# Graph attention: every low half on VectorE, and the graph stored by column blocks and tile pairs

**Trace summary.** The page is one execution under the profiler, slowest core; times in us unless marked ns, Lnnn a source line. Parts: engine busy times, 40 slices in busy tenths (PEclk is TensorE's granted clock), DMA queues, the critical chain, the costliest instruction groups (busy, mean ns, idle before and its releaser), DMA issues. The chain is left out here.

```text
span 1486.4 us, 18384 instructions; the slowest of 8 cores (1477.0 to 1486.4 us)
## 1 busy us (share of the span) xinstructions
PE 1268.6 (85%) x6545; PEld 903.4 (61%) x6545; DVE 1022.2 (69%) x1933; ACT 612.0 (41%) x929; POOL 462.1 (31%) x388
## 2 busy tenths in 40 slices
PE   4789888998799857886889999889789999989973
PEld 1234335887566536856889998875555554655543
DVE  2456565665498554648999999755658868798743
ACT  2234436322233321235766766626323344423432
POOL 0000004200000342346655756420013456435541
PEclk9899999999799856996999999999769999999985
DMA  9999999420400000008999999710000000000000
GB/s 280 314 336 345 341 340 324 140 71 17 126 1 0 1 0 1 18 1 129 177 158 155 152 148 161 123 54 1 10 1 1 1 1 1 2 1 0 2 1 12
DMA packets 57291, 146.54 MB, mean 99 GB/s; under 512 B 8169, under 2 KB 22024, under 8 KB 50545
## 3 DMA queue, kind: packets, MB, share of 16 engines
q1 hardware_dynamic: 32449, 101.06, 21.1%
q0 software_dynamic: 24752, 44.31, 18.3%
HBM read 144.93 MB, written 0.43 MB: 98 GB/s over the span
## 5 line engine op out<-in xcount | busy, mean ns | idle before, releaser
L353 PE MATMUL gc_acc<-gc_cols,gc_xs 128*128 128x512 f32 x416 | 193.0, 620 | 50.0 <-DVE gc_xs L421 39.3
L1403 PE MATMUL ga_acc<-h_hi,ga_e_lo 128*128 128x258 f32 (+1 forms) x676 | 200.6, 297 | 30.7 <-DVE X L1344 17.1
L2200 POOL TENSOR_TENSOR X<-X 128x624 f32<-128x624 f32 (+12 forms) x124 | 161.2, 1300 | 170.3 <-ACT X L2349 169.4
L1405 PE MATMUL ga_acc<-h_hi,ga_e_hi 128*128 128x258 f32 (+1 forms) x676 | 198.0, 293 | 0.0
L1404 PE MATMUL ga_acc<-h_lo,ga_e_hi 128*128 128x258 f32 (+1 forms) x676 | 197.9, 293 | 0.0
L1332 DVE SCALAR_TENSOR_TENSOR ga_ring<-ga_ab,f 128x512 f32<-128x512 f32 (+1 forms) x182 | 177.2, 1026 | 3.2 <-ACT ga_ab L1275 3.2
L353 PEld LDWEIGHTS gc_acc<-gc_cols,gc_xs 128*128 128x128 f32 x416 | 80.5, 198 | 161.7 <-issue 149.6
L2349 ACT ACTIVATE X<-at_psR 128x832 f32<-128x832 f32 (+6 forms) x132 | 97.4, 738 | 144.4 <-PE at_psR L2291 71.5
L1403 PEld LDWEIGHTS ga_acc<-h_hi,ga_e_lo 128*128 128x128 f32 (+1 forms) x676 | 134.9, 200 | 34.5 <-DVE X L1344 18.1
L1255 POOL DMA_DIRECT2D ga_ring<-in_adjT x91 | 111.7, 1302 | 114.3 <-DVE ga_ring L1332 106.1
L1404 PEld LDWEIGHTS ga_acc<-h_lo,ga_e_hi 128*128 128x128 f32 (+1 forms) x676 | 135.0, 200 | 0.0
(11 more groups left out here) (353 smaller groups left out, 2439.1 us busy)
## 6 DMA issues: line engine op xcount, KB each, us to landing
gc_rows<-in_adj SPq DMA_DIRECT2D x26, 1664.0 KB, 15.9
ga_ring<-in_adjT POOLq DMA_DIRECT2D x78, 512.0 KB, 6.6
gc_cols<-in_adjT SPq DMA_DIRECT2D x26, 1024.0 KB, 18.5
gc_ring<-in_adjT SPq DMA_DIRECT2D x26, 512.0 KB, 13.1
gc_ring<-in_adjT SPq DMA_DIRECT2D x13, 256.0 KB, 2.9
ga_ring<-in_adjT POOLq DMA_DIRECT2D x13, 256.0 KB, 6.1
hy_win<-in_in_wT SPq DMA_DIRECT2D x1, 2336.0 KB
X<-in_x SPq DMA_DIRECT2D x1, 1408.0 KB
```

The lines of the kernel that those rows point to most:

```text
L353: ins = pe.matmul(acc[:, b, c, :], xs[:, t, c * P:(c + 1) * P], cols[:, t % COLS, b * BLK:(b + 1) * BLK], start=(t == 0), stop=(t == NT - 1))
L1403: pe.matmul(to, lo, h_hi[0:r, 2 * k + j, :], start=(k + j == 0), stop=False)
L1405: ins = pe.matmul(to, hi, h_hi[0:r, 2 * k + j, :], start=False, stop=last)
L2200: eng.tensor_tensor(to, to, got, ALU.add).then_inc(done, 1)
```

**Timings so far.**

| | before |
|---|---|
| measured time, median of 3 | 1491.63 us (1491.17 to 1505.05) |
| span of the profiled execution, slowest core | 1486.4 us |
| spans of the 8 cores | 1477.0 to 1486.4 us |
| busy: TensorE, VectorE, ScalarE, GpSimd | 1268.6, 1022.2, 612.0, 462.1 us |
| L1228, low halves on VectorE | 61, 76.9 us busy |
| L1228, low halves on GpSimd | 30, 82.7 us busy |
| L1332, shifts on VectorE | 182, 177.2 us busy |
| L1255, accumulating DMAs issued on GpSimd | 91; of 512 KB: 6.6 us from issue to landing |

**Computes.**

```python
def _L1_gnn_ref(nodes, adj_bias_mat, weight, conv_weight1, conv_weight2, bias):
    h = nodes @ weight
    f1 = h @ conv_weight1
    f2 = h @ conv_weight2
    logits = f1 + f2.T
    coefs = jax.nn.softmax(jax.nn.leaky_relu(logits, negative_slope=NEG_SLOPE) + adj_bias_mat, axis=-1)
    vals = coefs @ h + bias
    return vals

# --- layer 0 (adj_ffn) ---
x = x + _L0_gnn_ref(_layernorm(x, axis=-1), adj, L0_gnn_W, L0_gnn_b)
x = x + _L0_ffn_ref(...)
# --- layer 1 (adj_ffn) ---
x = x + _L1_gnn_ref(_layernorm(x, axis=-1), adj, L1_gnn_weight, L1_gnn_conv_weight1, L1_gnn_conv_weight2, L1_gnn_bias)
x = x + _L1_ffn_ref(...)
```

**Change tried.** GpSimd no longer subtracts: `low` is now done by VectorE for every step, with one semaphore in place of two. The graph comes in two more inputs, `adj_blocks` for the six full blocks and `adj_tail` for the short one, in which the two tiles of a pair lie side by side for each partition. The ring buffer holds a pair's columns side by side as well, so that one DMA takes 4,096 contiguous bytes for each partition (2,048 in the short block) where it took twice 2,048 (1,024).

```diff
@@ -1175,7 +1175,7 @@
 ROW_TILES = [(b, s) for b in range(len(GAT_BLOCKS)) for s in range(GAT_BLOCKS[b][1] // P)]
 
 
-def stage_gat(nc, X, mv3, amax, h_hi, h_lo, f1, f2_top, f28, f20, ident, ones, own, io, adjT):
+def stage_gat(nc, X, mv3, amax, h_hi, h_lo, f1, f2_top, f28, f20, ident, ones, own, io, adj_blocks, adj_tail):
 
 
 
@@ -1188,11 +1188,11 @@
     STEPS = NBK * PAIRS
     AHEAD = 8
     BANKS = 7
-    HALVES, POOL_EVERY, FINISH = 4, 3, 2
+    HALVES, FINISH = 4, 2
     ROW_OF = {x: i for i, x in enumerate(ROW_TILES)}
     with ExitStack() as ctx:
         m = Mem(nc, ctx)
-        ring = m.sb("ga_ring", [P, PAIRS, 2, BLK])
+        ring = m.sb("ga_ring", [P, PAIRS, 2 * BLK])
         e_hi = m.sb("ga_e_hi", [P, HALVES, 2, BLK], F32R)
         e_lo = m.sb("ga_e_lo", [P, HALVES, 2, BLK], F32R)
         ab = m.sb("ga_ab", [P, 2, 2, BLK])
@@ -1208,30 +1208,18 @@
         chain = m.sem("ga_chain")
         spread_done, col_ready, ab_ready = m.sem("ga_spread_done"), m.sem("ga_col_ready"), m.sem("ga_ab_ready")
         shifted, exp_ready, pair_used = m.sem("ga_shifted"), m.sem("ga_exp_ready"), m.sem("ga_pair_used")
-        hi_ready, lo_dve, lo_pool = m.sem("ga_hi_ready"), m.sem("ga_lo_dve"), m.sem("ga_lo_pool")
+        hi_ready, lo_ready = m.sem("ga_hi_ready"), m.sem("ga_lo_ready")
         acc_full, rs_ready, acc_read = m.sem("ga_acc_full"), m.sem("ga_rs_ready"), m.sem("ga_acc_read")
-        srcT = adjT.rearrange("(k j p) i -> p k j i", p=P, j=2)
+
+        def pair_of_block(b, k):
+            src = adj_blocks[b - 1, k] if b else adj_tail[k]
+            return src.rearrange("p j i -> p (j i)")
 
         def subs(b):
             return BLOCKS[b][1] // P
 
-        def on_pool(n):
-            return n % POOL_EVERY == POOL_EVERY - 1
-
-        def low(eng, n):
-
-            b, k = divmod(n, PAIRS)
-            w = BLOCKS[b][1]
-            eng.wait_ge(hi_ready, n + 1)
-            if n >= HALVES:
-                eng.wait_ge(pair_used, n - HALVES + 1)
-            eng.tensor_tensor(e_lo[:, n % HALVES, :, 0:w], ring[:, k, :, 0:w], e_hi[:, n % HALVES, :, 0:w].bitcast(F32),
-                              ALU.subtract).then_inc(lo_pool if on_pool(n) else lo_dve, 1)
-
-        def wait_low(eng, n):
-
-            there = sum(on_pool(i) == on_pool(n) for i in range(n + 1))
-            eng.wait_ge(lo_pool if on_pool(n) else lo_dve, there)
+        def pair_in_ring(k, w):
+            return ring[:, k, 0:2 * w].rearrange("p (j i) -> p j i", j=2)
 
         def bank(b, s):
             return ROW_OF[b, s] % BANKS
@@ -1250,18 +1238,14 @@
                 def add_weights(n):
 
                     b, k = divmod(n, PAIRS)
-                    c0, w = BLOCKS[b]
                     pool.wait_ge(shifted, n + 1)
-                    pool.dma_start(ring[:, k, :, 0:w], srcT[:, k, :, c0:c0 + w],
+                    pool.dma_start(pair_in_ring(k, BLOCKS[b][1]).rearrange("p j i -> p (j i)"), pair_of_block(b, k),
                                    accum_op=ALU.add).then_inc(pair_added[k], 16)
 
                 for n in range(AHEAD):
                     add_weights(n)
-                for n in range(STEPS):
-                    if on_pool(n):
-                        low(pool, n)
-                    if n + AHEAD < STEPS:
-                        add_weights(n + AHEAD)
+                for n in range(AHEAD, STEPS):
+                    add_weights(n)
 
             @block.scalar
             def _(act):
@@ -1282,13 +1266,13 @@
                     w = BLOCKS[b][1]
                     act.wait_ge(pair_added[k], (b + 1) * 16)
                     for j in range(2):
-                        ins = act.activation(ring[:, k, j, 0:w], ring[:, k, j, 0:w], ACT.Exp,
+                        ins = act.activation(pair_in_ring(k, w)[:, j, :], pair_in_ring(k, w)[:, j, :], ACT.Exp,
                                              bias=f20[:, 2 * k + j:2 * k + j + 1])
                     ins.then_inc(exp_ready, 1)
                     act.wait_ge(exp_ready, n + 1)
                     if n >= HALVES:
                         act.wait_ge(pair_used, n - HALVES + 1)
-                    act.activation(e_hi[:, n % HALVES, :, 0:w], ring[:, k, :, 0:w], ACT.Copy).then_inc(hi_ready, 1)
+                    act.activation(e_hi[:, n % HALVES, :, 0:w], pair_in_ring(k, w), ACT.Copy).then_inc(hi_ready, 1)
                     if k in (9, 12) and b + 2 < NBK:
                         rows_of_block(b + 2, (k - 9) // 3)
 
@@ -1326,12 +1310,22 @@
                     if k == 0:
                         dve.wait_ge(ab_ready, 2 * b + 2)
                     if b:
-                        wait_low(dve, n - PAIRS)
+                        dve.wait_ge(lo_ready, n - PAIRS + 1)
                     for j in range(2):
                         t = 2 * k + j
-                        ins = dve.scalar_tensor_tensor(ring[:, k, j, 0:w], ab[:, b % 2, 0, 0:w], f28[:, t:t + 1],
+                        ins = dve.scalar_tensor_tensor(pair_in_ring(k, w)[:, j, :], ab[:, b % 2, 0, 0:w], f28[:, t:t + 1],
                                                        ab[:, b % 2, 1, 0:w], ALU.add, ALU.max)
                     ins.then_inc(shifted, 1)
+
+                def low(n):
+
+                    b, k = divmod(n, PAIRS)
+                    w = BLOCKS[b][1]
+                    dve.wait_ge(hi_ready, n + 1)
+                    if n >= HALVES:
+                        dve.wait_ge(pair_used, n - HALVES + 1)
+                    dve.tensor_tensor(e_lo[:, n % HALVES, :, 0:w], pair_in_ring(k, w),
+                                      e_hi[:, n % HALVES, :, 0:w].bitcast(F32), ALU.subtract).then_inc(lo_ready, 1)
 
                 def finish(b):
 
@@ -1362,8 +1356,7 @@
                     shift(n)
                 for n in range(STEPS):
                     b, k = divmod(n, PAIRS)
-                    if not on_pool(n):
-                        low(dve, n)
+                    low(n)
                     if n + AHEAD < STEPS:
                         shift(n + AHEAD)
                     if k == 5 and b + 2 < NBK:
@@ -1390,7 +1383,7 @@
                         spread(b, z)
                 for n in range(STEPS):
                     b, k = divmod(n, PAIRS)
-                    wait_low(pe, n)
+                    pe.wait_ge(lo_ready, n + 1)
                     for j in range(2):
                         last = k == PAIRS - 1 and j == 1
                         r = LAST if last else P
@@ -2515,7 +2508,8 @@
             ones = mg.sb("ones", [P, P])
             stage_gat_prepare(nc, X, mv, h_hi, h_lo, f1, f2_top, f28, f20, ident, ones, io["gat_w"], io["gat_wT"],
                               io["gat_conv"], io["gat_b"])
-            stage_gat(nc, X, mv, amax, h_hi, h_lo, f1, f2_top, f28, f20, ident, ones, own, io, io["adjT"])
+            stage_gat(nc, X, mv, amax, h_hi, h_lo, f1, f2_top, f28, f20, ident, ones, own, io,
+                      io["adj_blocks"], io["adj_tail"])
         hn = m.sb("hn", [P, NQB, DM])
         xo = m.sb("xo", [P, NQB, DM])
         hn_mv = m.sb("hn_mv", [P, NQB, NH, 2])
@@ -2569,10 +2563,14 @@
         fgate2[n // 2, r * D:(r + 1) * D, r * NH:(r + 1) * NH] = a[f1 + "fgate_w"][:, n * D:(n + 1) * D].T
     centering = np.stack([np.eye(P) - np.kron(np.eye(2), np.full((D, D), 1.0 / D))] * DC).astype(np.float32)
     hl_b = a[f1 + "hl_b"].reshape(-1)
+    adjT = np.pad(adj.T, ((0, pad), (0, pad)))
+    pairs = adjT.reshape(NT // 2, 2, P, NP).transpose(0, 2, 1, 3)
     return {
+        "adj_blocks": np.stack([pairs[:, :, :, b * BLK:(b + 1) * BLK] for b in range(NB)]),
+        "adj_tail": pairs[:, :, :, NB * BLK:],
         "x": a["x"],
         "adj": np.pad(adj, ((0, pad), (0, pad))),
-        "adjT": np.pad(adj.T, ((0, pad), (0, pad))),
+        "adjT": adjT,
         "gcn_wT": a[l0 + "W"].T, "gcn_b": a[l0 + "b"],
         "w_x": a[f0 + "W_x"], "w_sliceT": a[f0 + "W_slice"].T, "b_x": a[f0 + "b_x"].reshape(H, PH).T,
         "b_slice": a[f0 + "b_slice"], "temp": a[f0 + "temperature"].reshape(H),
```

**After the run.** The edit saved 2.7% of the run time.

The changed kernel takes 1454.4 us in the median, against 1491.6 us: 37.2 us less. The medians stand at 0.9751; the ratio taken over all the runs is 0.9732 (95% interval 0.9677 to 0.9787), as one of the four runs before took 1505.05 us.

A forecast was written before the change was run, and what follows sets the result against it. TensorE and VectorE were taken to share the limit. Six blocks at 3.4 us less give 20 us, the short tail block perhaps 1 or 2, taking 1491.6 us to 1470 us, range 1460 to 1481.

The forecast's parts named there:

- What bounded the stage, and why: Column blocks: TensorE and VectorE share the limit; VectorE finishes late because of GpSimd's subtracts, 17.1 us of TensorE's idle time.
- What a block takes now: Full column block of 512: 39.6 us after the change, 3.4 less than the 43.0 us before.
- The short block and the first full one: Six blocks at 3.4 us each were to give 20 us, the short tail block perhaps 1 or 2.
- The clock: TensorE in a column block: busy time alone makes 0.127 us a matmul, 39.5 us a block; no clock change foretold.
- Each of the 30 subtracts costs VectorE about 3 us, by holding up a shift: VectorE's steps: one shift takes 3.91 us beside a GpSimd subtract of 2.88 us, where 0.70 would do.
- The transfers would stand in the way with the old layout: Accumulating transfers: 3.2 us a pair against a 3.0 us step; packets twice as long make room, without their own gain.
- The rival that the prediction built on this step: Transfers as slow per byte as before, step stays 3.3 us, VectorE later: about 1498 us; no chance of its own.

**Why the prediction was wrong: the cause was right, its size was not.**

**What bounded the stage, and why: right.** The prediction said that VectorE comes late to the finish of a block, so that TensorE waits, and that it is late because each subtract of GpSimd holds up one of VectorE's shifts. The main cause of the 37.2 us is that GpSimd no longer subtracts beside VectorE, and the runs show it. With the low halves moved to VectorE and the graph stored as before, the kernel took 1454.64 us where the one before took 1489.83 on the same chip. With a subtract put back on GpSimd whose result nobody reads, it took 1503.06 us and the shifts took 176.8 us in place of 120.6. With memsets in the same place, longer in sum than the subtracts, it took 1453.74 us and the shifts stayed at 1.40 us for two. TensorE's wait for the finish, 17.1 us before, was 0.2 us after the change.

The Trainium skill, "SBUF — State Buffer", section "Who interferes with whom", says that a VectorE instruction with two SBUF inputs contends with a GpSimd instruction that reads SBUF and not with one that only writes it. Both shift and low half have two SBUF inputs, and the runs agree: 3.73 us for two shifts beside the subtract, 1.40 us beside the memsets. The instructions of the finish, which take their sums from PSUM, kept their 0.48 us beside a subtract (766.98, beside the one from 766.73 to 769.59).

**What a block takes now: mis-sized.** The prediction took 43.0 us for a full block before, from TensorE's matmul count in a window and 312 matmuls a block, and 39.6 us after. The first figure was the faulty one: the spreading of the row terms adds 16 recorded matmuls to a block, 328 in all. From the finish of one block to the next, three blocks in a row average 44.9 us before ((900.36 - 765.60) / 3, from the timeline) and 40.1 us after ((873.84 - 753.65) / 3). That is 14.6 us in three blocks, 4.9 us a block and not 3.4. Over the last five full blocks the stage gained 22.0 us where the prediction had 17. After the change TensorE, 39.7 us busy in a block of 40.1, was the limit, as predicted.

**The short block and the first full one: the step that failed most.** The prediction gave them 3.4 us and "perhaps 1 or 2", some 5 us; they gained 15.5 us (81.3 to 65.8 us). VectorE runs 8 steps ahead, so shifts of 512 columns already fall into the short block's steps, while TensorE has only 12 matmuls a step there: VectorE alone sets the pace and what is saved on it counts in full. Its 48 full shifts went from 55.0 to 33.7 us in this stretch, for 7.6 us more of low halves: 13.7 of the 15.5 us. In the same stretch TensorE had also waited 7.0 us, in 7 waits, straight for a low half that GpSimd was making; that wait is gone too. The two mis-sized terms add up to 37.5 us against the 21 or 22 foretold. The stage also began 3.5 us later in the profiled run after than in the one before, so the spans differ by 33.5 us only. These figures are of core 7, the slowest in both profiles. Over all eight cores the attention, from its first product to its last, took 293.3 to 299.3 us before and 261.6 to 261.8 us after.

**The clock: left out.** The prediction took TensorE's busy time of before as the least that its work can take, at a granted clock of 0.96. Part of it was the price of its pauses: after one of 4.7 us it ran for about 6 us at half clock, 11 matmuls in 2 us in place of 19. With the pauses gone the clock was 1.00 in the window from 730 to 930 us and TensorE's busy time over the program fell by 12.2 us. A block's 328 matmuls took 41.5 us busy before (183.78 / 1452 x 328) and 39.7 us after (198.34 / 1637 x 328). The predicted 39.5 us was near this by chance: too few matmuls at too slow a clock.

**Each of the 30 subtracts costs VectorE about 3 us, by holding up a shift: too much, and not only a shift.** The row that was read, a shift of 3.91 us in place of 0.70, is what most of the full-sized subtracts did. Others held up a low half or the diagonals instead:

```profile
883.26 2.88 POOL L1228 TENSOR_TENSOR ga_e_lo<-ga_ring,ga_e_hi 128x1024 fp32r<-128x1024 f32 x1
883.29 3.94 DVE L1228 TENSOR_TENSOR ga_e_lo<-ga_ring,ga_e_hi 128x1024 fp32r<-128x1024 f32 x1
```

The four of the short block were shorter (1.76 us each), and those beside a finish, or behind the last shift, cost little or nothing. In sum the shifts fell by 56.6 us and the low halves and diagonals, counted at their lengths after, by 10.6 us: 67.2 / 30 = 2.2 us for each subtract, in the mean. The error did no harm, since the sum went by VectorE's undisturbed rhythm: predicted 37.3 us a block, measured 37.2 us busy (185.59 us of 200, times 40.1).

**The transfers would stand in the way with the old layout: wrong.** The prediction divided the queue's busy share by the pairs, got 3.2 us a pair, and concluded that a step of 3.0 us needed the longer packets. The old layout ran at 1454.64 us with all low halves on VectorE, at an 18.0% share of the queue, and no engine waited more than 0.4 us for a transfer. At the start of the attention core 7 of that kernel moved 197 GB/s, 2.7 us for a pair of 512 KB. Its window (from and to, length, then busy us and instructions of TensorE, its weight loads, VectorE, ScalarE and GpSimd, then granted clock, busy share of the DMA engines and GB/s):

```profile
690.00:730.00 40.00, 39.85 (x307) 39.67 (x307) 39.93 (x61) 32.60 (x51) 19.26 (x16) 0.86 1.11 197
```

So 3.2 us a pair was what the queue showed when it was asked for no more, and not its floor. The new layout alone took 1482.39 us, ratio 0.9957 (0.9941 to 0.9972). The rival that the prediction built on this step, transfers that hold the kernel at 1498 us, had no ground.

**What stays open.** Why the layout is worth 7 us while GpSimd still subtracts. With the layout alone VectorE's shifts took 170.0 us in place of 177.2, which would account for it: GpSimd's full-sized subtracts took 2.8 us in the mean in place of 2.9, a held shift some 3.5 us in place of 3.9, and TensorE's wait for the finish was 10.0 us in place of 17.1. What made the subtracts shorter is not shown. The issue of a transfer takes 0.86 us in place of 1.20 there too; no run held the issue apart from the packets.

**What to carry to other kernels.**

Before giving VectorE's overflow to GpSimd, look in the timeline at VectorE's instruction beside it: here an offloaded subtract that VectorE does in 1.14 us lengthened VectorE's own work by 2.2 us in the mean, so the help cost more than it gave, while memsets cost nothing. Count the gain separately in the first blocks of a stage, where another engine can set the pace, and count the pauses of TensorE with the half-clock time behind them. A queue's busy share near 100% does not show that it is at its limit; look whether its consumer waits for a transfer.

**What the runs showed of the hardware that was not expected.**

- A subtract of 128 x 1024 float32 on GpSimd (2.7 to 2.9 us) held up VectorE's shifts even with no tensor in common; three memsets of the same size (3.32 us together) did not. By the recorded starts VectorE was held whether its shift began 0.47 us ahead of the subtract (797.80 and 798.27) or 0.21 us behind the spare one (838.20 and 837.99).
- Packets of 4,096 bytes in place of 2,048 cut the issue of an accumulating transfer on GpSimd from 1.20 to 0.86 us, but the queue's share of the span only from 18.3% to 16.8%: for 44.31 MB, 272 us against 244 us (0.168 x 1452.9).
- The time from issue to landing of a 512 KB pair grew from 6.6 to 7.9 us as the steps came faster, with the old packets and with the new, and nothing waited for it.
- In the run with the low halves alone moved, the granted clock also fell where TensorE did not pause, on the cores 4 to 7 and not on the cores 0 to 3. The same window of core 7 and of core 0 there, with the columns of the window above:

```profile
890.00:900.00 10.00, 10.00 (x77) 10.00 (x77) 8.38 (x11) 7.25 (x10) 3.61 (x3) 0.81 1.12 200
...
890.00:900.00 10.00, 10.00 (x85) 10.00 (x85) 9.20 (x13) 8.18 (x11) 4.31 (x5) 1.00 1.11 186
```

TensorE was busy for all 10 us on both, with 77 matmuls at a clock of 0.81 and 85 at 1.00. The attention, from its first product to its last, took 265.4 to 267.3 us on the cores 4 to 7 and 261.7 to 261.8 us on the cores 0 to 3, as long as on every core of the changed kernel. The old layout is thus no slower where the clock stayed up. The kernel with the new layout and the memsets had such a fall on the cores 4 to 7 as well (263.1 to 263.2 us), so the layout does not bring it about; what does is open.
